# Softplus in one ScalarE function, and du halved between GpSimd and VectorE, in a Mamba layer that is followed by three convolution layers

**Profiler page.** How to read it: one execution, slowest core, us unless ns; L and a number is a source line. 1 busy time by engine, 2 the same in 40 slices (tenths; PEclk the granted TensorE clock), 3 DMA queues, 4 the chain that set the end, 5 groups by cost and what they waited for, 6 DMA issues and landing times.

```text
span 2466.3 us, 23889 instructions; the slowest of 8 cores (2456.5 to 2466.3 us)
## 1 busy us (share of the span) xinstructions
PE 1808.6 (73%) x6962; PEld 815.8 (33%) x6962; DVE 2250.6 (91%) x2252; ACT 1389.1 (56%) x2323; POOL 2115.7 (86%) x684
## 2 busy tenths in 40 slices
PE   1667667767767766776776676676569899799888
PEld 0212222222222222222222222222125455598777
DVE  3399999999999999999999999999969999799878
ACT  0466666666666667666676766666533222365322
POOL 1499999999999999999999999999949899666356
PEclk9788888888888888888888888888779999899899
DMA  5566777666777766677776666777610000000001
GB/s 160 94 98 114 113 104 119 109 94 100 119 109 106 118 107 95 104 121 105 110 120 97 97 111 116 104 114 117 102 48 0 0 1 0 1 14 13 10 25 45
DMA packets 123251, 205.75 MB, mean 83 GB/s; under 512 B 23792, under 2 KB 28912, under 8 KB 121968
## 3 DMA queue, kind: packets, MB, share of 16 engines
q1 hardware_dynamic: 120288, 202.72, 50.0%
q10 hardware_dynamic: 2832, 1.49, 0.3%
HBM read 13.29 MB, written 4.19 MB: 7 GB/s over the span
## 4 chain that ended last, share of the span: by engine, by line
POOL 37%; issue 16%; DVE 15%; PE 15%; DMA 7%; ACT 5%; SPq 3%; ACTq 1%; POOLq 0%; DVEq 0%
POOL arena L1003 18%; PE bank L424 15%; POOL arena L1013 7%; DMA arena<-arena 6%; POOL over L1022 5%; SPq L365 3%; DVE v_part L1303 3%; POOL arena L994 3%; DVE arena L1174 3%; POOL over L1025 3%; DVE arena L1166 2%; ACT bank L728 2%; POOL over L1028 1%; DVE arena L1313 1%; ACT L733 1%
## 5 line engine op out<-in xcount | busy, mean ns | idle before, releaser
L1166 DVE TENSOR_TENSOR_SCAN arena<-bank,state,arena 128x512 f32<-128x512 f32 x1024 | 1225.8, 1263 | 58.2 <-issue 46.4
L1003 POOL TENSOR_TENSOR arena<-arena 128x2048 f32<-128x2048 f32 x256 | 1154.3, 4542 | 10.2 <-DMA arena<-arena 10.2
L728 ACT ACTIVATE bank<-arena,a_neg 128x512 f32<-128x512 f32 x1024 | 700.4, 688 | 545.0 <-DVE arena L1166 539.8
L424 PE MATMUL bank<-arena,w_early 128*128 128x512 f32 x960 | 526.4, 671 | 77.5 <-ACT arena L781 34.0
L424 PE MATMUL bank<-arena,w_c 128*128 128x512 f32 x704 | 406.6, 714 | 153.9 <-DVE arena L1182 152.0
L424 PE MATMUL bank<-arena,sum_sel 128*32 128x512 f32 x2048 | 317.3, 708 | 252.9 <-DVE arena L1174 249.7
L1013 POOL TENSOR_TENSOR arena<-arena 128x2048 f32<-128x2048 f32 x96 | 434.0, 4521 | 66.0 <-ACT state L717 66.0
L1174 DVE TENSOR_TENSOR arena<-arena,bank 128x2048 f32<-128x2048 f32 x160 | 362.8, 2267 | 16.0 <-PE bank L424 15.9
L424 PEld LDWEIGHTS bank<-arena,w_early 128*128 128x128 f32 x960 | 188.8, 212 | 422.4 <-issue 361.7
L424 PEld LDWEIGHTS bank<-arena,w_c 128*128 128x128 f32 x704 | 159.2, 232 | 360.1 <-DVE arena L1182 184.2
L424 PE MATMUL bank<-v_part,w_hl 128*128 128x256 f32 x1728 | 227.7, 292 | 22.0 <-DVE v_part L1303 19.4
(11 more groups left out here) (136 smaller groups left out, 1911.8 us busy)
## 6 DMA issues: line engine op xcount, KB each, us to landing
arena<-arena SPq DMA_DIRECT2D x512, 256.0 KB, 4.7
arena<-arena SPq DMA_DIRECT2D x768, 64.0 KB, 4.0
xres<-in_x SPq DMA_DIRECT2D x8, 1024.0 KB, 12.7
out<-arena SPq DMA_DIRECT2D x16, 256.0 KB, 2.0
arena<-over SPq DMA_DIRECT2D x32, 64.0 KB
arena<-in_w SPq DMA_DIRECT2D x2, 576.0 KB, 5.8
arena<-in_t_rot SPq DMA_DIRECT2D x1, 1024.0 KB, 6.9
arena<-in_conv_rows ACTq DMA_DIRECT2D x1, 512.0 KB
```

The costliest lines, as they stand in the source:

```text
L424: return pe.matmul(dst, lhs, rhs, start=start, stop=stop)
L728: act.activation(da_ps[i % DA_BANKS][:, :], delta_rep[h][:, d, :], ACT.Exp, scale=a_neg[:, QUADS * k + d:QUADS * k + d + 1]).then_inc(S["d ...
L1003: pool.tensor_tensor(chain[q % X_BUFS], du_rep[h], b_sb[g].unsqueeze(1).broadcast_to([C, QUADS, T]), ALU.mult).then_inc(S["drive_ready"], 1)
L1166: dve.tensor_tensor_scan(x, da_ps[i % DA_BANKS][:, :], x, state[:, QUADS * k + d:QUADS * k + d + 1], ALU.mult, ALU.add).then_inc(S["scan_r ...
```

**Timings so far.**

| | before |
|---|---|
| median of 3 runs | 2466.22 us |
| the profiled execution | 2468.09 us |
| its span, slowest core (all 8: 2456.5 to 2466.3) | 2466.3 us |
| VectorE busy | 2250.6 us (91%) |
| GpSimd busy | 2115.7 us (86%) |
| TensorE matmul busy | 1808.6 us (73%) |
| ScalarE busy | 1389.1 us (56%) |
| one tile of layer 0 (from one table load at line 733, 805.1 us, to the next, 858.7) | 53.6 us |

**Task.**

```python
xn = (xf - mu) * rsqrt(var + 1e-05) * ln_w + ln_b
xin, z = split(xn @ W_in.T); u = silu(conv1d(xin) + conv_b)
dt, B, C = split(u @ W_xproj.T)
delta = softplus(dt @ W_dt.T + b_dt)
h = exp(delta * A) * h + (delta * u) * B      # for each of the 16 states
y = (h * C).sum() + u * D
x = x + (y * silu(z)) @ W_out.T
```

**Patch.** ScalarE loads the function table that holds Softplus, writes both halves of delta out of PSUM, and loads the former table again, all in one block behind the fourth decay of step -6. Abs, Relu, Exp, Ln and the sum on VectorE are gone, and so is stage "delta". du has a tile of its own; at step -4 GpSimd makes half 0 of it and VectorE, behind its second scan, half 1. The DMA queue waits for each half by itself.

```diff
-    "xdbl": -7, "dt": -6, "delta": -5, "du": -4, "rep0": -4, "rep1": -2,
+    "xdbl": -7, "dt": -6, "du": -4, "rep0": -4, "rep1": -2,
...
-        delta, tmp = halves(), halves()
-        du = tmp
+        delta, du = halves(), halves()
...
-                        sp.wait_ge(S["du_ready"], t + 1)
+                        sp.wait_ge(S[f"du{h}_ready"], t + 1)
...
                 t = tile_at(w, "dt")
-                if t is not None and n < HALVES:
+                if t is not None and n == 3:
+                    steps_of_time(t)
+
+            def steps_of_time(t):
+                act.preload_act_table_set(SOFTPLUS)
+                if t:
+                    act.wait_ge(S["du0_ready"], t)
+                    act.wait_ge(S["du1_ready"], t)
+                for h in range(HALVES):
                     if t:
-                        act.wait_ge(du_in[n], rep_done * t)
-                    act.wait_ge(S["dt_ready"], HALVES * t + n + 1)
-                    act.activation(tmp[:, n, :], mid_ps[n][:, :], ACT.Abs, bias=dt_b[:, n:n + 1]).then_inc(S["abs_done"], 1)
-                    act.wait_ge(S["abs_done"], HALVES * t + n + 1)
-                    act.activation(mid_ps[n][:, :], mid_ps[n][:, :], ACT.Relu,
-                                   bias=dt_b[:, n:n + 1]).then_inc(S["relu_done"], 1)
-                if t is not None and n == 2:
-                    act.wait_ge(S["abs_done"], HALVES * (t + 1))
-                    act.activation(tmp, tmp, ACT.Exp, scale=-1.0).then_inc(S["exp_done"], 1)
-                if t is not None and n == 3:
-                    act.wait_ge(S["exp_done"], t + 1)
-                    act.activation(tmp, tmp, ACT.Ln, bias=1.0).then_inc(S["sp_ready"], 1)
+                        act.wait_ge(delta_in[h], rep_done * t)
+                    act.wait_ge(S["dt_ready"], HALVES * t + h + 1)
+                    a = act.activation(delta[:, h, :], mid_ps[h][:, :], ACT.Softplus, bias=dt_b[:, h:h + 1])
+                a.then_inc(S["delta_ready"], 1)
+                act.preload_act_table_set(LN_EXP)
...
                     pool.wait_ge(S["delta_ready"], t + 1)
-                    pool.tensor_tensor(du, delta, u[t % U_BUFS], ALU.mult).then_inc(S["du_ready"], 1)
+                    if t:
+                        pool.wait_ge(du_in[0], rep_done * t)
+                    pool.tensor_tensor(du[:, 0, :], delta[:, 0, :], u[t % U_BUFS][:, 0, :],
+                                       ALU.mult).then_inc(S["du0_ready"], 1)
...
-                t = tile_at(w, "delta")
+                t = tile_at(w, "du")
                 if t is not None and d == 1:
-                    dve.wait_ge(S["relu_done"], HALVES * (t + 1))
-                    dve.wait_ge(S["sp_ready"], t + 1)
-                    for h in range(HALVES):
-                        if t:
-                            dve.wait_ge(delta_in[h], rep_done * t)
-                        a = dve.tensor_tensor(delta[:, h, :], mid_ps[h][:, :], tmp[:, h, :], ALU.add)
-                    a.then_inc(S["delta_ready"], 1)
+                    dve.wait_ge(S["delta_ready"], t + 1)
+                    if t:
+                        dve.wait_ge(du_in[1], rep_done * t)
+                    dve.tensor_tensor(du[:, 1, :], delta[:, 1, :], u[t % U_BUFS][:, 1, :],
+                                      ALU.mult).then_inc(S["du1_ready"], 1)
```

More of the change, by code:

```diff
@@ L56 @@
 SILU = "silu_and_others"
+SOFTPLUS = "softplus"
 AT = {
     "norm_in": -12, "variance": -11, "xn": -10, "xc1": -10, "xc0": -9, "silu": -8,
[1 row of a table removed]
[1 row of a table added]
     "b0": -4, "b1": -3, "b2": -2, "b3": -2, "c1": -2, "c3": 1,
@@ L304, in build @@
             gshift_ready g_ready cen_ready sq_ready var_ready lnv_ready rs_ready hist_done xn_ready
-            xc_ready z_ready u_ready zs_ready xdbl_ready dts_ready dt_ready abs_done relu_done exp_done
-            sp_ready delta_ready du_ready skip_done cbc_ready drive_ready da_ready
+            xc_ready z_ready u_ready zs_ready xdbl_ready dts_ready dt_ready
+            sp_ready delta_ready du0_ready du1_ready skip_done cbc_ready drive_ready da_ready
             scan_ready st_saved prod_ready pprod_ready sums_done gate_done proj_ready x0_upd
@@ L735, in gates @@
                     act.wait_ge(S["skip_done"], HALVES * (t - U_BUFS + 1))
-                    act.wait_ge(S["du_ready"], t - U_BUFS + 1)
+                    act.wait_ge(S["du0_ready"], t - U_BUFS + 1)
+                    act.wait_ge(S["du1_ready"], t - U_BUFS + 1)
                 for n, h in enumerate((1, 0)):
```

**Effect.** New time over old: 0.9913, so faster.

| | before | after |
|---|---|---|
| median | 2466.22 us | 2443.88 us (5 runs, 2441.65 to 2517.79) |
| ratio of undisturbed runs | | 0.9913, 95% interval 0.9899 to 0.9927 |
| span of the profiled execution | 2466.3 us | 2441.7 us |
| ScalarE's first table load of a tile (line 733), first and 32nd start | 57.7, 1717.9 us | 57.2, 1693.8 us |
| mean tile, from these two (31 tiles) | 53.56 us | 52.79 us |

The account below looks back on a forecast made before the run. GpSimd and VectorE together bound layer 0; 32 times 1.18 us off GpSimd's du is 38 us, less a few for the block and first tile: about 36 us, giving 2430 us, between 2417 and 2460 in 8 cases of 10.

Parts of the forecast that it names:

- take turns in holding each other: Layer 0: GpSimd busy 51.40 and VectorE 51.93 of 53.7 us a tile, idling 2.30 and 0.97 us for each other.
- a few microseconds off its sum: Deduction for the softplus block and the first tile, from 38 us of gain to about 36 us.
- 1.18 us comes off the chain of every tile: GpSimd's du product, halved from 2.373 to about 1.19 us, shortens each layer 0 tile by 1.18 us.
- 0.7 to 1.0 as forecast: Forecast time in us of VectorE's new du product, 512 columns from SBUF.
- the forecast 38: Layer 0 gain in us before deductions: 32 times the 1.18 us taken off GpSimd's du.
- the forecast 2430: Predicted kernel time in us, 1.5% less than before; between 2417 and 2460 in 8 cases of 10.
- VectorE comes out 0.3 to 0.6 us lighter: VectorE per tile: loses two sums of 0.674 us, gains one du product priced at 0.7 to 1.0.
- The block of 3.9 us should hardly be felt: ScalarE's two table loads and two activations between two decays; decays ready ahead and other VectorE work cover the block.
- the three decays held ready: Decays ready ahead of ScalarE's softplus block, giving VectorE 3.6 us of scans meanwhile.
- The way to the other side: Strongest counter-case: the 3.9 us block without decays stalls scans by 2 us a tile; time about 2492 us.

**Why the prediction was right in direction and 14 us too hopeful.**

**The main cause of the gain: half of du left GpSimd.** The prediction said that GpSimd and VectorE take turns in holding each other, that du lies in the stretch of GpSimd which leads to VectorE's wait, and that shortening it shortens every tile of layer 0. That held. Before, du took 2.37 us of GpSimd and a tile in the running pattern 53.64 us; in the change du takes 1.27 us of it and a tile 53.01 us. 31 times 0.63 us are 20 of the 24.6 us between the two spans. With the softplus function alone and du left whole on GpSimd, the time was 0.9994 of before (interval 0.9964 to 1.0024) and a tile 53.63 us: Abs, Relu, Exp and Ln on ScalarE and two VectorE sums gone, and no gain, since VectorE only waited longer (2.15 us in place of 0.97).

The other 4 to 5 us come once, in the first tile, and the prediction had their sign wrong: it took a few microseconds off its sum for the block and the first tile. In the first tile nothing else keeps GpSimd busy yet, the shorter softplus lies on the path, and the first drive starts at 89.6 us in place of 94.2.

**The main cause of the shortfall: the step "1.18 us comes off the chain of every tile".** It counted the instruction that gets shorter and not what its other half does to its neighbours. VectorE's half reads delta and u from SBUF while GpSimd, which reads SBUF all the time, is at work, and whichever comes second stands. In the change both halves start within 0.2 us: VectorE's takes 1.63 us (median) and not 0.7 to 1.0 as forecast, and the drive behind GpSimd's half is held for 0.45 us. So about 1.1 us came off GpSimd's stretch (the half takes 1.27 us and not 1.19), 0.45 went back on, and 15.75 us became 15.15. Over 32 tiles that is some 18 us less than the forecast 38, and the start of the layer gave 4 to 5 of them back. With VectorE's operand taken from PSUM, and a state copy moved so that the extra activation hid nothing, the product took 0.66 us, the drive was undisturbed, the stretch was 14.68 us, and the kernel took 2429.76 us; with the copy moved but the operand left in SBUF it took 2443.08 us. With the PSUM operand VectorE's product is also issued one step earlier; that step alone, with the operand in SBUF, gained nothing (a tile of 53.04 us against the change's 53.01). So these 13 us are the price of the meeting. That 2429.76 is the forecast 2430 is in part luck: a tile was 1.04 us shorter than before and not 1.18, and the first drive started 7.5 us earlier, which the forecast had not counted.

The Trainium skill has the rule, in "SBUF — State Buffer", section "Who interferes with whom": a VectorE instruction with two SBUF inputs contends with a GpSimd instruction that reads SBUF, one with at most one SBUF input does not (outside 2-port modes, which a tensor_tensor does not have), the ports that the two engines share are an exclusive lock, and the order of issue decides who is blocked. The traces agree: VectorE's product took 0.66 us with one operand in PSUM and left GpSimd's at 4.52; with both in SBUF it took 1.63 us behind GpSimd's half of du and 4.91 us behind a drive, and 0.67 us where it was first, with GpSimd's product then at 5.04.

**"VectorE comes out 0.3 to 0.6 us lighter" was wrong, and did no harm to the time.** It came out 0.2 us heavier a tile (52.16 against 51.93 us). It still had 0.8 us of waits. With its product issued one step earlier, still from SBUF, VectorE was first and took 0.67 us in place of 1.63, GpSimd paid 0.5 us in its stead, and the tile was the same, 53.04 against 53.01 us.

**"The block of 3.9 us should hardly be felt" was right in the change, with 0.2 us to spare.** Six scans in a row ran through it without a gap, as forecast from the three decays held ready. The way to the other side, scans stalled by 2 us a tile, did not come about. But the margin is not that of the decays: the copy of the last states behind the block ended 0.2 us before GpSimd's product needed it. Moving it ahead of the block gained nothing by itself (2443.08 us), and one more activation of 0.66 us in the block, with VectorE's operand in PSUM, used the margin up and cost GpSimd a wait of 0.58 us, which hid all that the PSUM operand won (ratio 0.9909 to the kernel before, against 0.9913 for the change). I had not looked at what else stands in ScalarE's queue behind the block.

**What the function really brought is room and timing.** With du halved and the old softplus kept, the kernel was 3.75% slower (2564.72 us): VectorE reached its product 0.17 us after GpSimd had begun a drive and stood until the drive ended, 4.9 us in the median over the tiles, which made it the engine that sets the time. I had treated the two parts of the change as additive; they are not.

**What to carry to other kernels.**

When work moves between GpSimd and VectorE, price it with the neighbour running: look at how many operands come from SBUF, and take the price of a VectorE instruction with one PSUM operand only for one that has a PSUM operand too. Move it so that it meets a short GpSimd instruction, or starts ahead of a long one, or give it an operand in PSUM. And when a repair gains nothing, look ahead of the repaired stretch for a new wait of the size of the gain before the theory is dropped: here two losses of half a microsecond each hid behind the other.

**What the runs showed of the hardware.**

- One 128x512 product on VectorE with both operands in SBUF took 0.67 us where it started ahead of GpSimd's instruction, 1.63 us behind a GpSimd product of 1.27 us, 4.91 us behind one of 4.5 us, and 0.98 us where it met only the last 0.4 us of one. The margin can be hundredths of a microsecond. In the first tile of the change VectorE (first line) started 0.05 us ahead of GpSimd (second line), and there GpSimd's half paid, 1.76 us in place of 1.27; two later tiles of the 32 went the same way:

```profile
75.79 0.69 DVE L1193 TENSOR_TENSOR arena<-arena 128x512 f32<-128x512 f32 x1 [17.87 <-ACT arena L802]
...
75.84 1.76 POOL L998 TENSOR_TENSOR arena<-arena 128x512 f32<-128x512 f32 x1 [40.87 <-ACT arena L802]
```

- The time in which an engine stands counts as busy in these records: the change's VectorE shows no idle time for it, only an instruction that is 1 us too long. VectorE, busy for 98% of the tile (52.16 of 53.00 us), was not the limit: with 1 us less to do it gave the same tile.
- A change of the function table took 1.283 us and nothing visible beside it: the first activation of the new table starts 0.02 us after the load ends, and the load 0.02 us after the last activation of the old one. The Trainium skill, "ScalarE: Activation LUTs", section "What ACT_TABLE_LOAD costs", gives the same 1283 ns for the load and about 1380 ns of drain on top; the load agrees, the drain is not to be seen in this trace, where a whole change costs 1.3 us.
- Softplus took 0.684 us for 128x512 out of PSUM with a bias column, against 0.672 for Abs in the kernel before.
